# A routed two-expert block on one core: output order, half-tile signals, filler rows and base sums moved

## What was changed

- A tile's hidden values are kept in two half banks (four banks instead of three), and matmuls, activations and outputs signal each other by halves. The gathers use banks 4 and 0 instead of 4 and 7.
- The output of a tile stands one tile behind its hidden matmuls, ahead of the turning of rows; that of the last gathered tile stands behind the first loaded tile's hidden matmuls.
- The filler rows' positions are made after four of the first eight one-hot tiles; the last two groups' low parts move between one-hot tiles, and the first gather waits for them group by group.
- The tile table is computed in one piece after all one-hots. The low weights of parts 5 to 7 are spread over the first loaded tiles.
- The gating of the four gathered tiles moves from VectorE to ScalarE, one in each of iterations 5 to 8. The token numbers' iota moves behind GpSimd's second scatter.
- The fp16 parts of the last five outputs are signalled and added one by one; VectorE's base sums stand ahead of its last two outputs' gating; two of the four stores are issued by ScalarE's queue.

```diff
@@ sync: stores
-            for i, q in enumerate(chunks):
+            for i, q in list(enumerate(chunks))[0::2]:
                 sp.wait_ge(out_ok, i + 1)
                 sp.dma_start(out_view[:, q, :], out_sb[:, q, :]).then_inc(stored, 16)
@@ gpsimd: scatters
+                if t == 1:
+                    pool.iota(token_i[:], [[1, TOKENS]], base=0, channel_multiplier=0).then_inc(tokens_set, 1)
@@ scalar
+            def first_gated(t):
+
+                act.wait_ge(loaded[t], 16)
+                act.wait_ge(first_out_ok, t + 1)
+                act.activation(y_sb[:, t, :], y_sb[:, t, :], ACT.Copy, scale=in_f[:, t, GATE:GATE + 1]).then_inc(gated_ok, 1)
...
-                act.wait_ge(hid_in_ps, t + 1)
                 for b in range(BLOCKS):
-                    mm = act.activation(hid[:, t % HIDS, b, :], hid_ps[t % HID_PS][:, b * P:(b + 1) * P], ACT.Gelu_apprx_tanh,
+                    h = HALVES * t + b // HALVES
+                    if b % HALVES == 0:
+                        act.wait_ge(hid_in_ps, h + 1)
+                    mm = act.activation(hid[:, t % HIDS, b, :], hid_ps[h % len(hid_ps)][:, (b % HALVES) * P:(b % HALVES + 1) * P], ACT.Gelu_apprx_tanh,
                                         bias=b1[:, experts[t], b:b + 1], scale=1.0 / WSCALE)
-                mm.then_inc(hid_ok, 1)
-                if 1 <= t <= EARLY:
+                    if b % HALVES == HALVES - 1:
+                        mm.then_inc(hid_ok, 1)
+                if 1 <= t < EARLY + 1:
                     first_out(t - 1)
...
+                if EARLY + 1 <= t < 2 * EARLY + 1:
+                    first_gated(t - EARLY - 1)
+
+            for i, q in list(enumerate(chunks))[1::2]:
+                act.wait_ge(out_ok, i + 1)
+                act.dma_start(out_view[:, q, :], out_sb[:, q, :]).then_inc(stored, 16)
@@ tensor: output
-                pe.wait_ge(hid_ok, t + 1)
                 for b in range(BLOCKS):
+                    if b % HALVES == 0:
+                        pe.wait_ge(hid_ok, HALVES * t + b // HALVES + 1)
                     mm = pe.matmul(to, hid[:, t % HIDS, b, :], w2_sb[:, e, b * P:(b + 1) * P], start=False, stop=b == BLOCKS - 1)
@@ tensor: loaded tiles
-            output(EARLY - 1, experts[EARLY - 1])
-            for t in range(EARLY, N_TILES + LAG + 1):
+            for t in range(EARLY, N_TILES + 2):
                 if t < N_TILES:
                     hidden(t, experts[t])
-                if t + LAG < N_TILES:
-                    turn_rows(t + LAG)
...
-                if EARLY + LAG <= t < N_TILES + LAG:
-                    output(t - LAG, experts[t - LAG])
-                if t - LAG - 1 >= SCATTERED:
-                    sum_last(t - LAG - 1)
+                if t <= N_TILES:
+                    output(t - 1, experts[t - 1])
+                if t + LAG < N_TILES:
+                    turn_rows(t + LAG)
+                if t - 2 >= SCATTERED:
+                    sum_last(t - 2)
@@ vector: last group
                     places(g)
-                    rows_low(g)
-                    one_hots(0)
+                    counted()
+                    one_hots(0, 0, STARTS[2])
+                    pads()
+                    rows_low(2)
+                    one_hots(0, STARTS[2], STARTS[3])
+                    rows_low(3)
+                    one_hots(0, STARTS[3])
                     gates(g)
                     slots(g)
@@ vector: loaded tiles
-            for t in range(EARLY):
-                first_gated(t)
-
-            for t in range(EARLY, N_TILES + LAG):
+            for t in range(EARLY, N_TILES + 1):
                 if t + LAG < N_TILES:
                     copy_rows(t + LAG)
                 if t + LAG + 1 < N_TILES:
                     split_rows(t + LAG + 1)
-                if t >= EARLY + LAG:
-                    gated(t - LAG)
+                if t + 2 in (6, 7):
+                    low_weights(t + 2)
+                if t - 1 >= EARLY:
+                    gated(t - 1)
+                if t == N_TILES - 2:
+                    summed = [base_sum(DVE_CHUNKS[0])]
+                if t == N_TILES - 1:
+                    summed.append(base_sum(DVE_CHUNKS[1]))
```

More of the change, by code:

```diff
@@ L54 @@
 LANES = 32
-HID_PS, HIDS, XS = 3, 3, 3
+HALVES, HIDS, XS = 2, 3, 3
 LAG = 2
@@ L67 @@
  COPY_VALUES, ATTEND, RESIDUAL, X1_T, COPY_X1_T, STATS, ROOT, NBIAS, ROWS, ROUTE, CHOOSE, EXP_LOGITS,
- RANKS, FILL, SEND_A, SEND_B, W1_HIGH, W1_LOW, NUMBERS, HIGH, LOW) = range(31)
+ RANKS, FILL, SEND_A, SEND_B, W1_HIGH, W1_LOW, HIGH, LOW) = range(30)
 TIMES = {
@@ L99 @@
     LOW: [27.25, 34.3],
-    NUMBERS: [22.0],
 }
@@ L254, in gated_block @@
         RANK, COUNT = LOGIT + max(SIZES) * EXPERTS, 0
-        gather_ps = [bank[4], bank[7]]
+        gather_ps = [bank[4], bank[0]]
         count_bank = bank[2]
         xs_ps = [bank[0], bank[4]]
-        hid_ps = [bank[1], bank[5], bank[3]]
+        hid_ps = [bank[1], bank[5], bank[3], bank[7]]
         y_ps = [bank[2], bank[6]]
@@ L437, in _ @@
             pool.tensor_copy(edge[:], edge_i[:]).then_inc(numbers_set, 1)
+            pool.wait_ge(numbers_set, 6)
             pool.memset(zeros[:], 0.0).then_inc(zeros_set, 1)
-            pool.iota(token_i[:], [[1, TOKENS]], base=0, channel_multiplier=0).then_inc(tokens_set, 1)
             pool.memset(pad_rows[:], 0).then_inc(pool_set, 1)
@@ L444, in _ @@
             pool.memset(pad_rows[:, TARGET:TARGET + 1], NO_TARGET).then_inc(pads_set, 1)
-            pool.wait_ge(numbers_set, 6)
             for step, g in ORDER:
@@ L573, in _ @@
                 elif step == ROWS:
+                    if g == GROUPS - 1:
+                        bias_high()
                     fill_rows(g)
@@ L584, in _ @@
                     weights_hi(w1_hi, w1_sb, ld_w1, w1hi_ok, g)
-            bias_high()
             act.activation(gelu_first[:], tanhs[:], ACT.Gelu_apprx_tanh)
@@ L728, in gather @@
                     pe.wait_ge(q_ok, GROUPS)
-                    pe.wait_ge(low_ok, GROUPS)
                 if e >= 2:
@@ L733, in gather @@
                     pe.wait_ge(hot_ok, e * TILES + t + 1)
+                    if e == 0 and t in STARTS:
+                        pe.wait_ge(low_ok, STARTS.index(t) + 1)
                     for c in range(2):
@@ L785, in hidden @@
                     pe.wait_ge(w1_ok, t + 1)
-                if HID_PS <= t < LAG + HID_PS - 1:
-                    pe.wait_ge(hid_ok, t - HID_PS + 1)
                 for b in range(BLOCKS):
-                    to = hid_ps[t % HID_PS][:, b * P:(b + 1) * P]
+                    h = HALVES * t + b // HALVES
+                    to = hid_ps[h % len(hid_ps)][:, (b % HALVES) * P:(b % HALVES + 1) * P]
                     f = slice(b * P, (b + 1) * P)
@@ L793, in hidden @@
                     mm = pe.matmul(to, w1_lo[:, e, f], hi, start=False, stop=True)
-                mm.then_inc(hid_in_ps, 1)
+                    if b % HALVES == HALVES - 1:
+                        mm.then_inc(hid_in_ps, 1)
             def output(t, e):
@@ L801, in output @@
                 if t - 2 >= SCATTERED:
-                    pe.wait_ge(y16_ok, t - 1 - SCATTERED)
+                    pe.wait_ge(y16_ok, 2 * (t - 1 - SCATTERED))
                 to = y_ps[t % 2][:, 0:P]
                 pe.matmul(to, sel[:, t:t + 1].to_broadcast((P, P)), b2_16[:], start=True, stop=False)
-                pe.wait_ge(hid_ok, t + 1)
                 for b in range(BLOCKS):
+                    if b % HALVES == 0:
+                        pe.wait_ge(hid_ok, HALVES * t + b // HALVES + 1)
                     mm = pe.matmul(to, hid[:, t % HIDS, b, :], w2_sb[:, e, b * P:(b + 1) * P], start=False, stop=b == BLOCKS - 1)
@@ L811, in sum_last @@
                 i = t - SCATTERED
-                pe.wait_ge(y16_ok, i + 1)
                 if i == 0:
@@ L815, in sum_last @@
                     pe.wait_ge(xs_ok, N_TILES - EARLY)
[L816 to L823, removed]
+                for c in range(2):
+                    pe.wait_ge(y16_ok, 2 * i + c + 1)
+                    for h in range(2):
+                        for j in range(HALF):
+                            to = sum_ps[h][:, j * P:(j + 1) * P]
+                            at = whose[:, i, (h * HALF + j) * P:(h * HALF + j + 1) * P]
+                            mm = pe.matmul(to, at, y_16[:, i, c, :], start=i == 0 and j == 0 and c == 0, stop=i == LAST - 1 and j == HALF - 1 and c == 1)
+                        if i == LAST - 1 and c == 1:
+                            mm.then_inc(last_ps[h], 1)
             experts = [slice(e, e + 1) for e in range(EXPERTS)]
@@ L904, in lanes @@
             def lanes():
-                v.wait_ge(numbers_set, 6)
                 n = then(v.tensor_tensor(lane[:, 0:1], lane_at[:], lane_i[:], ALU.add))
@@ L911, in _, with one_hots @@
             pos_made = {}
-            def one_hots(e):
+            def one_hots(e, a=0, b=TILES):
                 v.wait_ge(dve, pos_made[GROUPS - 1])
-                for t in range(TILES):
```

(66 more changed lines are left out.)

## The computation

```python
x = x + tanh(g_xattn) * xattn(k=ctx, v=ctx, q=layernorm(x))
# ffn, on layernorm(x):
logits = einsum('bsd,ed->bse', x, gate_w)
probs = softmax(logits); topk_probs, topk_idx = top_k(probs, 2)
h = gelu(einsum('bsd,fed,bske->bskf', x, w1, oh) + b1[topk_idx])   # 128 -> 512
y = einsum('bskf,def,bske->bskd', h, w2, oh) + b2[topk_idx]        # 512 -> 128
x = x + tanh(g_ffn) * sum(y * topk_probs[..., None], axis=-2)
```

## Baseline

| | us |
|---|---|
| median of 3 runs | 98.57 (98.53 to 100.66) |
| profiled execution, own time | 98.16 |
| its span in the profile | 96.4 |

### Profiler output for the unedited kernel

The page is one execution under the profiler, slowest core; times in us unless marked ns, Lnnn a source line. Parts: engine busy times, 40 slices in busy tenths (PEclk is TensorE's granted clock), DMA queues, the critical chain, the costliest instruction groups (busy, mean ns, idle before and its releaser), DMA issues.

```text
span 96.4 us, 2735 instructions
## 1 busy us (share of the span) xinstructions
PE 77.2 (80%) x828; PEld 66.7 (69%) x828; DVE 69.1 (72%) x313; ACT 55.6 (58%) x170; POOL 49.7 (52%) x81
## 2 busy tenths in 40 slices
PE   4968997676857438898848399999999999999930
PEld 1355665364654326898837299999999999999930
DVE  2179729998979899999859865659978755324970
ACT  4185599897996594533652744765765765741000
POOL 6965499006777777760000487754745646205600
PEclk9999999996555555899999999999999999999999
DMA  2999997950121111352055455521001011086015
GB/s 24 302 401 428 428 428 313 308 164 12 43 62 55 55 55 55 115 154 73 0 125 121 113 147 133 132 73 53 27 14 46 8 43 31 17 231 211 0 53 164
DMA packets 11630, 12.58 MB, mean 130 GB/s; under 512 B 1363, under 2 KB 10599, under 8 KB 11360
## 3 DMA queue, kind: packets, MB, share of 16 engines
q1 hardware_dynamic: 10384, 10.01, 32.5%
q0 software_dynamic: 1088, 2.05, 6.6%
q10 hardware_dynamic: 144, 0.35, 1.5%
HBM read 8.18 MB, written 4.42 MB: 131 GB/s over the span
## 4 chain that ended last, share of the span: by engine, by line
PE 39%; DVE 29%; DMA 10%; issue 5%; SPq 4%; ACT 4%; POOL 3%; DVEq 1%; POOLq 0%
PE bank L807 18%; DMA dispatched<-pad_rows 5%; PE bank L791 4%; PE bank L793 4%; PE bank L792 4%; DMA wp<-in_wpack 4%; SPq L328 3%; PE bank L774 2%; DMA in_rows<-dispatched 2%; POOL rstd L411 2%; DVE x L941 2%; PE bank L684 2%; DVE xn L877 2%; DVE stats L948 1%; DVE hot L917 1%
## 5 line engine op out<-in xcount | busy, mean ns | idle before, releaser
L598 ACT ACTIVATE hid<-bank,wp 128x128 f32<-128x128 f32 x92 | 26.3, 368 | 21.1 <-PE bank L793 21.1
L459 POOL DMA_INDIRECT results<-y_sb,in_rows x18 | 18.0, 1000 | 21.6 <-DVE y_sb L1111 11.4
L807 PE MATMUL bank<-w_sb,hid 128*128 (+1 forms) x184 | 25.7, 282 | 0.9 <-ACT hid L598 0.9
L807 PEld LDWEIGHTS bank<-w_sb,hid 128*128 128x128 f32 x184 | 22.3, 192 | 1.4 <-ACT hid L598 1.4
L374 POOL DMA_INDIRECT dispatched<-rows,slot x16 | 15.8, 990 | 9.9 <-DVE slot L1012 6.0
L791 PE MATMUL bank<-xs_t,w_hi 128*128 128x128 f16 x76 | 13.7, 219 | 0.6 <-DVE w_lo L1030 0.4
L792 PE MATMUL bank<-xs_t,w_hi 128*128 128x128 f16 x76 | 13.7, 219 | 0.0
L793 PE MATMUL bank<-xs_t,w_lo 128*128 128x128 f16 x76 | 13.7, 219 | 0.0
L1105 DVE COPY xs_t<-bank 128x256 f16<-128x256 f16 x19 | 5.5, 291 | 4.5 <-PE bank L774 4.3
L791 PEld LDWEIGHTS bank<-xs_t,w_hi 128*128 (+1 forms) x76 | 7.5, 98 | 0.9 <-issue 0.9
L792 PEld LDWEIGHTS bank<-xs_t,w_hi 128*128 (+1 forms) x76 | 7.4, 98 | 0.2
(11 more groups left out here) (176 smaller groups left out, 180.7 us busy)
## 6 DMA issues: line engine op xcount, KB each, us to landing
w_sb<-in_w SPq DMA_DIRECT2D x2, 2048.0 KB, 11.1
in_rows<-dispatched SPq DMA_DIRECT2D x23, 65.0 KB, 1.9
results<-zeros SPq DMA_DIRECT2D x1, 1024.0 KB, 4.9
res<-results SPq DMA_DIRECT2D x4, 256.0 KB, 3.7
dispatched<-pad_rows SPq DMA_DIRECT2D x9, 65.0 KB, 4.6
ctx_sb<-in_ctx_t SPq DMA_DIRECT2D x1, 512.0 KB, 5.3
out<-out_sb SPq DMA_DIRECT2D x4, 128.0 KB, 2.0
wp<-in_wpack ACTq DMA_DIRECT2D x1, 342.0 KB, 3.6
```

Of the source, the lines that this page charges most:

```text
L459: pool.indirect_dma_start(results_dram, bass.IndirectOffsetOnAxis(ap=in_rows[:].bitcast(U32)[:, t, TARGET:TARGET + 1], axis=0), y_sb[:, t, ...
L598: mm = act.activation(hid[:, t % HIDS, b, :], hid_ps[t % HID_PS][:, b * P:(b + 1) * P], ACT.Gelu_apprx_tanh, bias=b1[:, experts[t], b:b + ...
L807: mm = pe.matmul(to, hid[:, t % HIDS, b, :], w2_sb[:, e, b * P:(b + 1) * P], start=False, stop=b == BLOCKS - 1)
```

## Expected

From 36 us two chains meet, TensorE's four gathered tiles and the later-ending filler rows' landing; 1.8 + 1.0 + 0.6 = 3.4, plus about 0.5 at the end, gives 98.57 - 3.9, about 94.7 us, range 93.0 to 97.0.

## Measured

The edit saved 4.5% of the run time.

The changed kernel takes 94.05 us (median of 4 runs, 93.75 to 94.77) against 98.62 before (4 runs, 98.53 to 100.66): the ratio is 0.955, with a 95% interval from 0.948 to 0.962. The profiled execution has a span of 92.4 us, 4.0 less.

What follows compares the result with a forecast made beforehand.

Steps and rivals of the forecast that it cites:

- 1.8 us for the filler rows: Loading gathered rows back: filler positions made near 36.0 instead of 37.81 let loads start about 1.8 us earlier, near 45.6.
- two other terms: TensorE's hole between 49.0 and 56.4 us: 1.0 from outputs lagging one tile, about 0.6 from unloading VectorE's path.
- the rows that GpSimd sends: Ahead of the loads: GpSimd's own sends end at 42.85 us and were expected to have landed before loads start.
- its first three terms: Gain at the full stage's end: 1.8 filler rows, 1.0 output order, 0.6 VectorE's path, together 3.4 us.
- The part ahead of 36 us: Until 36 us the change only swaps small work; no gain was counted there.
- The period of gathered tiles: TensorE's gathered tiles: period falls from 3.06 to about 2.6 us; three periods give 1.35, TensorE ready near 47.3.
- Output order and VectorE's path: TensorE's hole of 3.0 us: one output of 1.0 fits in; low weights and gating leaving VectorE give about 0.6.
- The end: Final stores: one queue took 1.97 us over four stores; two queues save about 0.5.
- The way to slower: Outputs one tile behind wait for activations: 0.28 over 19 later tiles is 5.3, ending at 100.0; slower by over 2%: 0.04.

## Looking back

### Why the prediction was right, and which steps missed

It forecast 94.7 us with a range of 93.0 to 97.0, and 94.05 was measured. The direction and the place were right, but some terms were not.

**The main cause.** The gain is TensorE's idle time between 41 and 57 us. Its waits there fell from 4.1 to 0.3 us, and the span fell by 4.0. Two chains had to become short for that: the one through the three engines' orders, and the one that brings the rows. The orders of TensorE, ScalarE and VectorE were needed: with signals by whole tiles, outputs two tiles behind, and VectorE's weights and gating in one block put back together, the kernel took 1.000 of the time before (interval 0.995 to 1.006), although rows were loaded 3.1 us earlier than before. The early part was needed too: with those orders kept, but filler positions, token iota, lane numbers and store queue put back, the ratio was 0.986 (0.979 to 0.992), and TensorE waited 1.5 us for rows. Which of these early pieces matters stays open: filler positions put back alone cost nothing (0.952), and iota, lane numbers and queue were not put back one by one. Each of the three orders put back alone cost only 0.66 to 0.75 us, about 2.1 in sum and none clear of noise; together they cost all 4.5. One seems to cover for another as long as the rest is there.

**The step that missed: 1.8 us for the filler rows as a gain by itself.** The prediction took the filler rows' landing as the chain that ends last and added the full shift to two other terms. The loads came even 3.6 us earlier (47.42 to 43.78), because the filler positions were made 3.2 earlier (34.57 instead of 37.81), 1.2 of it from a shorter routing part. But early filler positions alone in the kernel before gave 0.997 (0.992 to 1.003), and late ones alone in the changed kernel cost nothing clear (94.18 us; TensorE waited 1.4 us for rows, having come sooner at a higher clock, and its next output was only 0.3 late). In the first case the third loaded tile stood on VectorE behind the gating of a gathered tile, which waited for its output through ScalarE; earlier rows didn't move it (copy at 54.25 instead of 54.12, in a profile whose gathered tiles were 0.6 late by the clock). The chain of waits named the last link for the first loaded tile. It didn't say that the next link stood right behind. In the changed kernel it shows ahead of the loads themselves: their last wait is no longer for filler rows but for the rows that GpSimd sends, which were expected to have landed by then (SyncE's waits):

```profile
SPq L353 <- DMA dispatched<-rows,slot: 0.2, 1, 0.2
```

That the sum came near (3.9 forecast, 4.6 measured) is partly luck: TensorE's idle time bounds what its first three terms can give together, and they were not each right.

**The part ahead of 36 us, put at nothing.** It was said that the change only swaps small work there. The last choice of experts came 1.2 us earlier, first before, then after:

```profile
34.04 0.24 DVE L974 TENSOR_TENSOR chosen<-choice 128x16 bf16<-128x16 f32 x1
```

```profile
32.88 0.24 DVE L991 TENSOR_TENSOR chosen<-choice 128x16 bf16<-128x16 f32 x1
```

At the first of the four such choices 0.75 of this was there (18.58 instead of 19.33), 0.2 of it already ahead of the place where GpSimd's iota had held VectorE up; the other 0.4 came between the second and the third, where the lane numbers had stood at 22.24. What this is worth in the whole was not measured by itself.

**The period of gathered tiles.** A period was the time from one gathered tile's output to the next. Predicted about 2.6 us for three; measured 2.56, but for two. The first ran mostly at the lower clock: its gather took 1.71 us and its output 1.68, where later ones took 0.89 and 0.95, so 1.55 was lost. This is the chain of the changed kernel (start, duration, piece):

```profile
38.52 1.71 PE bank L752 x16
40.22 0.11 PE bank L821
40.33 1.68 PE bank L825 x8
...
42.68 0.89 PE bank L752 x16
43.63 0.95 PE bank L825 x8
```

The start of the gathered tiles, 1.3 us earlier than before (hidden matmuls from 37.05 instead of 38.36), was eaten by this: the second tile's began at 41.85, before at 41.87. TensorE was ready for loaded rows at 47.65, where 47.3 was said.

**Output order and VectorE's path.** Predicted 1.0 and 0.6. Putting the old output order back alone cost 0.74, VectorE's block alone 0.66. As terms of a sum these are near, within wide noise; as causes they can't be added, as the run with all three orders put back shows.

**The end.** Predicted 0.5 for two store queues; from the final sums to the end it fell by 0.2 (4.27 to 4.07). The term was mis-sized: issuing fell from 1.97 to 1.04 us on each queue, but the final sums, 1.42 us for four, are made one after another ahead of the last store. The Trainium skill, "Trainium Kernel Development and Optimization", section Key Constraints, says that issuing DMAs from several engines only saves the sequencers' issue time; this trace agrees, with 0.2 us won.

**The way to slower.** It was feared that outputs one tile behind would wait for the activations. They did not: in the changed kernel's profile the 184 output matmuls had no idle time before them (last number).

```profile
L825 PE MATMUL bank<-w_sb,hid 128*128 (+1 forms) x184 | 26.4, 288 | 0.0
```

### What to carry to other kernels

Where an engine stands idle between two stages, look past the wait that ends last: list what stands next behind it on every in-order queue, for a shift of one link is worth only the distance to the next. Test a change of several parts also by putting its parts back together, since single ones can each seem small and hide that all are needed. Work moved off a busy engine's path should go where its transfers and its shared resources are idle too.

### What the runs showed of the hardware

GpSimd's iota of 128x1024 held up VectorE. In the kernel before it ran at 15.76 for 0.99 us, and a small VectorE instruction that took 0.17 in later groups took 0.92 and ended with it, at 16.76 (in the changed kernel, where the iota stands elsewhere, it took 0.26 at 15.62). The timeline, GpSimd and VectorE:

```profile
15.76 0.99 POOL L441 IOTA token_i<- 128x1024 int32 x1
```

```profile
15.84 0.92 DVE L954 TENSOR_SCALAR half_var<-meanvar 128x2 f32<-128x2 f32 x1
...
20.22 0.17 DVE L954 TENSOR_SCALAR half_var<-meanvar 128x2 f32<-128x2 f32 x1
```

In the changed kernel the iota moved to 55.59, and there a cast took 0.71 instead of 0.22, while a copy out of a PSUM bank just before it took its usual 0.29 under the same iota; TensorE had no wait from it.

```profile
55.59 1.03 POOL L461 IOTA token_i<- 128x1024 int32 x1
```

```profile
55.79 0.29 DVE L1134 COPY xs_t<-bank 128x256 f16<-128x256 f16 x1 [0.84 <-PE bank L791]
56.00 0.71 DVE L1126 CAST parts<-in_rows 128x128 f16<-128x128 f32 x1
```

The Trainium skill, "SBUF — State Buffer", section Who interferes with whom, says that VectorE and GpSimd share one pair of ports under an exclusive lock: of two instructions that need it, the one issued first holds it throughout, and the other blocks fully. Both places agree, as the stretched VectorE instruction ended within 0.1 us of the iota's end. That it was these ports is not shown by a trace.

The granted clock fell behind an idle stretch in one profile shown here. With the signals by whole tiles, the outputs two tiles behind and VectorE's block put back together, TensorE worked 4.27 of 7.40 us from 49.0 on, and its clock was 0.66 next:

```profile
49.00:56.40 7.40, 4.27 (x51) 3.51 (x48) 5.74 (x17) 3.63 (x14) 3.15 (x4) 0.94 0.53 122
56.40:60.00 3.60, 3.46 (x29) 3.17 (x30) 1.33 (x6) 1.37 (x5) 2.26 (x3) 0.66 0.45 112
```

That execution took 99.63 us, where the fastest of its kernel took 98.04. With filler positions early in the kernel before, an execution of 99.59 us shows the same, 4.43 of 7.40 us and then 0.66. The kernel before kept 1.00 in its profiled execution (98.16 us) with as much idle time, 4.41 of 7.40, so idle time alone doesn't settle it; the changed kernel, busy throughout, kept 1.00.
